# Local attention: exponentials and masks one tile earlier, two additions sooner, the gate function at the end of the second tile

### What is the reference?

```python
def attn_layer(x, Wqkv, qs, ksc, Wo):
    q, k, v = jnp.split(x @ Wqkv, 3, -1)
    ...
    q = l2norm(q) * qs
    k = l2norm(k) * ksc
    q = q * cos * scale + rotate_half(q) * sin * scale
    k = k * cos * inv + rotate_half(k) * sin * inv
    out = local_attention(q, k, v)
    return out.transpose(0, 2, 1, 3).reshape(b, n, INNER) @ Wo

def local_attention(q, k, v):
    ...
    sim = jnp.einsum('bhwie,bhwje->bhwij', bq, bk2) * QK_SCALE
    sim = jnp.where(mask, -jnp.finfo(sim.dtype).max, sim)
    attn = jax.nn.softmax(sim, -1)
    out = jnp.einsum('bhwij,bhwje->bhwie', attn, bv2)

def ffn_layer(x, g, bln, W1, b1, W2, b2):
    xn = (x - mu) / jnp.sqrt(var + 1e-05) * g + bln
    a, gate = jnp.split(xn @ W1 + b1, 2, -1)
    return a * jax.nn.gelu(gate, approximate=False) @ W2 + b2
```

### Which lines change?

ScalarE: the exponentials of an even tile are taken at the end of the odd tile before it, ahead of the copy of the projected output, and the mask of the following odd tile is written right behind them; the odd tiles keep their exponentials at their start. The gate function (`gelu`, three activations' worth of rows in two instructions, with a table load before and one behind) moves from the middle of tile 2, behind `copy_probs`, to the end of tile 1, behind `copy_projected`. In tile 0 the last projection copy goes ahead of the copies of the heads. VectorE: in tile 3 the second addition of the feed-forward output, and in tile 0 the addition of the rotated queries, go ahead of the softmax's maximum and subtraction.

```diff
@@ -862,7 +862,8 @@
                 for tt in range(TILES):
                     ahead = not (final and tt + 1 >= TILES)
                     further = not (final and tt + 3 >= TILES)
-                    exps(g, tt)
+                    if tt % 2 == 1:
+                        exps(g, tt)
                     if ahead:
                         copy_turned(g, tt + 1, 0)
                     if further:
@@ -880,6 +881,7 @@
                     if ahead:
                         copy_turned(g, tt + 1, 2)
                         copy_turned(g, tt + 1, 3)
+                    if ahead and tt % 2 == 1:
                         write_mask(g, tt + 1)
                     if further:
                         copy_qkv(g, tt + 3, 3, PROJECTION_BANK[tt][3], True)
@@ -888,8 +890,6 @@
                     copy_probs(g, tt, final)
                     if feed and tt == 0:
                         square_centred(g)
-                    if feed and tt == 2:
-                        gelu(g)
                     if feed and tt == 1:
                         copy_gate(g, 0, 0)
                     if further:
@@ -904,14 +904,19 @@
                         rnorm(g, tt + 3)
                     if feed and tt == 1:
                         copy_gate(g, 2, 1)
-                    copy_heads(g, tt, 0)
                     if further and tt == 0:
                         copy_qkv(g, tt + 3, 5, PROJECTION_BANK[tt][5], True)
+                    copy_heads(g, tt, 0)
                     copy_heads(g, tt, 1)
                     if further and tt > 0:
                         copy_qkv(g, tt + 3, 5, PROJECTION_BANK[tt][5], True)
                     if tt % 2 == 1:
+                        if ahead:
+                            exps(g, tt + 1)
+                            write_mask(g, tt + 2)
                         copy_projected(g, tt // 2)
+                    if feed and tt == 1:
+                        gelu(g)
                     if reload and tt == 0:
                         load_projection(l, 2)
             first = call * DEPTH * BODIES
@@ -926,6 +931,8 @@
                     for c in range(4):
                         copy_turned(first, 0, c)
                 rnorm(first, tt)
+            exps(first, 0)
+            write_mask(first, 1)
             body(0, 0, False, False)
             for l in range(0, DEPTH - 1):
                 for b in range(1, BODIES):
@@ -1031,13 +1038,15 @@
                         add_down(g, b, 0, 1)
                     if further:
                         norms(g, tt + 3)
+                    if feed and tt == 3:
+                        add_down(g, b, 1, 1)
+                    if nearer and tt == 0:
+                        add_rotated(g, tt + 2)
                     if ahead:
                         softmax_shift(g, tt + 1)
-                    if feed and tt == 3:
-                        add_down(g, b, 1, 1)
                     if feed and tt == 2:
                         gated(g, 0, 1)
-                    if nearer:
+                    if nearer and tt > 0:
                         add_rotated(g, tt + 2)
                     if feed and tt == 2:
                         gated(g, 1, 1)
```

### What does the profiler show before the change?

How to read it: one execution, slowest core, us unless ns; L and a number is a source line. 1 busy time by engine, 2 the same in 40 slices (tenths; PEclk the granted TensorE clock), 3 DMA queues, 4 the chain that set the end, 5 groups by cost and what they waited for, 6 DMA issues and landing times. The chain is left out here.

```text
span 5717.0 us, 161595 instructions
## 1 busy us (share of the span) xinstructions
PE 4567.5 (80%) x67664; PEld 2793.7 (49%) x67664; DVE 4160.6 (73%) x6571; ACT 4225.4 (74%) x8543; POOL 2652.0 (46%) x1155
## 2 busy tenths in 40 slices
PE   1000599999999999886666699999999999959888
PEld 0000366666666666532222366666666666625554
DVE  6889677777777777666556577777777777756766
ACT  4664477877777777648888677777787777738878
POOL 0000466666666666313443566566666666500430
PEclk6555799999999999977667799999999999979999
DMA  1000222222222222100000122222222222200000
GB/s 55 1 1 0 65 57 69 60 72 62 71 60 70 60 72 61 43 14 1 0 0 0 36 59 67 62 67 65 68 66 68 63 68 63 57 10 1 4 4 8
DMA packets 181291, 247.76 MB, mean 43 GB/s; under 512 B 52077, under 2 KB 80233, under 8 KB 180073
## 3 DMA queue, kind: packets, MB, share of 16 engines
q1 hardware_dynamic: 176264, 221.95, 15.6%
q10 hardware_dynamic: 4320, 15.73, 1.0%
HBM read 43.50 MB, written 5.24 MB: 9 GB/s over the span
## 5 line engine op out<-in xcount | busy, mean ns | idle before, releaser
L402 PE MATMUL PS<-arena 128*128 128x512 f32 x2304 | 1205.2, 620 | 58.3 <-DVE arena L1018 24.5
L1094 POOL TENSOR_TENSOR lns<-arena 128x1024 f32<-128x1024 f32 x192 | 542.2, 2824 | 831.0 <-DVE arena L980 440.9
L1094 POOL TENSOR_TENSOR arena<-arena 128x1024 f32<-128x1024 f32 x192 | 630.1, 3282 | 472.2 <-DVE arena L980 472.2
L969 DVE TENSOR_REDUCE arena<-arena 128x32 f32<-128x2048 f32 x192 | 438.9, 2286 | 462.6 <-ACT arena L769 462.6
L1097 POOL TENSOR_TENSOR lnc<-arena 128x1024 f32<-128x1024 f32 x192 | 548.9, 2859 | 0.0
L2489 POOL TENSOR_TENSOR arena<-arena 128x1024 f32<-128x1024 f32 x128 | 297.1, 2356 | 467.3 <-ACT arena L2320 467.3
L464 PEld LDWEIGHTS PS<-arena 64*64 64x64 f32 x24576 | 393.5, 135 | 238.4 <-issue 235.2
L402 PEld LDWEIGHTS PS<-arena 128*128 128x128 f32 x2304 | 367.6, 191 | 286.3 <-issue 93.6
L768 ACT ACTIVATE arena<-PS 128x512 f32<-128x512 f32 x768 | 479.8, 625 | 20.4 <-PE PS L402 10.2
L769 ACT ACTIVATE arena<-PS 128x512 f32<-128x512 f32 x768 | 484.6, 631 | 0.0
L1097 POOL TENSOR_TENSOR arena<-arena 128x1024 f32<-128x1024 f32 x192 | 479.7, 2499 | 0.0
(11 more groups left out here) (277 smaller groups left out, 10784.6 us busy)
## 6 DMA issues: line engine op xcount, KB each, us to landing
arena<-arena SPq DMA_DIRECT2D x2880, 64.0 KB, 2.0
arena<-in_L_ffn_Wqkv ACTq DMA_DIRECT2D x30, 512.0 KB, 4.1
arena<-in_L_ffn_Wo SPq DMA_DIRECT2D x48, 128.0 KB, 2.9
scratch<-arena SPq DMA_DIRECT2D x4, 1024.0 KB, 4.7
arena<-scratch SPq DMA_DIRECT2D x4, 1024.0 KB, 7.8
arena<-in_L_ffn_W SPq DMA_DIRECT2D x12, 341.0 KB, 3.2
arena<-in_L_ffn_Wqkv SPq DMA_DIRECT2D x6, 512.0 KB, 4.9
arena<-in_ffn_scales SPq DMA_DIRECT2D x12, 128.0 KB, 3.3
```

What stands on the lines that cost most here:

```text
L402: pe.matmul(PS[:, QKV + bank, :], xs[uu % 2][:, par * P:(par + 1) * P], w, start=True, stop=True).then_inc(qkv_ready, 1)
L969: dve.tensor_reduce(nrm[:, 3, :], h3(sq), AX_X, ALU.add).then_inc(norm2_own, 1)
L1094: pool.tensor_tensor(halves(heads(t2)), halves(heads(raws[par]))[:, :, ::-1, :], sine, ALU.mult)\
```

### How fast was the old version?

| what | before |
| --- | --- |
| median of three runs | 5736.77 us (5723.56 to 5736.94) |
| the profiled execution: its own time, its span | 5720.09 us, 5717.0 us |
| busy share of the span: PE, ACT, DVE, POOL | 80%, 74%, 73%, 46% |
| mean granted clock of TensorE | 0.889 |
| one body, 1802.00 to 1874.78 us, PE busy | 72.78 us, 70.11 us |
| its tile 2 (1802.00 to 1819.38): length, PE, ACT, DVE busy | 17.38, 16.44, 16.50, 13.92 us |
| its tile 3 (1819.38 to 1838.84) | 19.46, 18.73, 11.93, 15.02 us |
| then tile 0 (1838.84 to 1855.82) | 16.98, 15.98, 15.25, 12.13 us |
| then tile 1 (1855.82 to 1874.78) | 18.96, 18.96, 13.73, 15.80 us |

### Faster or slower?

Run time went up by 1.5%.

The changed kernel takes 5816.57 us, median of four runs (5809.91 to 5822.13), against 5733.0 us before, also of four (5723.56 to 5736.94): a ratio of 1.0148, with a 95% interval of 1.0129 to 1.0166. It is slower by 84 us.

A forecast was written before the change was run, and what follows sets the result against it. TensorE was taken to set the pace, busy 70.11 of 72.78 us. 2.75 - 0.3 - 1.73 = +0.72 us by body, +33 us in 46 bodies with a gate, less 3 us in first bodies: 5768 us, range 5730 to 5800 us.

The forecast's parts named there:

- The forecast sum: Per body with a gate: TensorE's new wait, less what comes back, less the waits won, +0.72 us.
- 2.75 - 0.3: Tile 2: TensorE stands still about 2.75 us for the first turned queries; 0.3 us comes back behind the scores.
- the waits for the second addition, the mask and the turned keys: TensorE's waits that the new order can remove: 0.73, 0.38 and 0.62 us by body, at most 1.73 us.
- The term for the turned keys: TensorE's wait for copies of turned keys can go with the even tiles' earlier exponentials and masks: 9.9 / 16 = 0.62 us.
- The way to the other side: Tile 2, paced by ScalarE, shortens later waits until 1 us of shift is left: -0.7 us by body, about 5703 us.

### Why was the prediction right and wrong?

**The direction was right, the size was not.** The forecast was 5768 us, with 5730 to 5800 us as its range; measured was 5816.57 us. A body is the unit of four tiles that the kernel repeats; 46 bodies work off a gate. The forecast sum was +0.72 us by body, and the bodies of the changed kernel are longer by 2.0 us.

**The main cause was forecast.** The prediction said that the gate function, put between the copy of the projected output and the first copy of turned queries, would hold ScalarE for 4.17 us and TensorE for about 2.75 us. In the trace of the changed kernel ScalarE is held from 1829.64 to 1833.81 us, and TensorE stands still for 2.68 or 2.69 us in tile 2 of each of the 22 bodies read. That this place is what makes the kernel slower is shown: with the gate function alone put back into the middle of tile 2 the kernel took 0.9834 of the time before (5623.77 us beside 5720.78 us), and with the gate function alone moved it took 1.0433 (5967.65 us). So within the change the new place costs a factor of 1.0148 / 0.9834 = 1.032, and the rest of the change gains.

**The step that failed is the price of that wait: "2.75 - 0.3".** It counted the wait as time alone and let 0.3 us of it come back. Nothing came back, and the wait had a second price. Behind it TensorE's granted clock fell to 0.50, and a projection that takes 1.02 us took 1.75 us. When three matmuls were added to fill the wait, the clock stayed at 1.00, tiles 2 and 3 fell from a median of 39.61 to 38.29 us in the shortest bodies (38.6 us in the median), and the whole kernel's ratio from 1.0148 to 1.0096. With the gate function in its old place they take 35.30 us. So the term was 39.61 - 35.30 = 4.3 us in place of 2.45 us: 38.29 - 35.30 = 3.0 us for the wait and 39.61 - 38.29 = 1.3 us for the clock (3.3 and 1.0 us if the medians are compared). The two bodies of the changed kernel in which the clock did not fall bear this out: they take 38.30 and 38.67 us. That the wait cost more than its 2.69 us is in part that ScalarE was still late afterwards: with the wait filled, TensorE waited another 0.17 us for the copies of the next keys. The low clock leaves more work undone than 1.3 us (9.16 us at a clock of 0.81 lose 1.74 us). That 0.17 us does not appear where the clock is low, which explains a part of the difference; the rest is not shown.

**The gains were mis-sized the other way.** The forecast took the waits for the second addition, the mask and the turned keys as an upper bound, 1.73 us by body. With the gate function in its old place the new order gains 2.30 us: 1.54 us in tiles 2 and 3, 0.76 us in tiles 0 and 1. The waits for the addition and the mask went as said. The term for the turned keys, 0.62 us, was wrong twice: in a steady body this wait is 0.43 us, since the 9.9 us that were divided hold longer waits in the last body of the call, and it is 0.43 us still with the new order. So it was not the exponentials that made TensorE wait there. What made up for it are waits that were left out, though the prediction's own numbers, 72.78 us with TensorE busy for 70.11, leave 2.67 us of idle time: TensorE's gap in the heads of tile 2 (0.29 us), the wait for the gated values (0.22 us) and the one for the normalised input of the feed-forward layer (0.29 us). All three are gone in the body shown with the gate function put back. In the lists of waits over the last two thirds of the first call the first two shrank and did not vanish (4.6 to 1.8 us and 8.7 to 6.7 us). Which of the moves took each of them away is not shown.

**The sum with the measured terms** is 4.3 - 2.3 = +2.0 us by body. That it meets the measured 2.0 us is no check of its own, as all its terms are differences of the same distances; what the runs add is the split into place, wait, clock and new order. Over the 46 bodies with a gate 2.0 us are 92 us, against 95 us between the two profiled executions and 84 us between the medians, whose ratio's interval is 74 to 95 us.

**The way to the other side** was that a lighter tile 2 would let all but 1 us of the shift come back. It did not: with the gate function put back TensorE is idle for only 0.17 of the 35.30 us of tiles 2 and 3, so behind the wait there was no slack left to shorten. Added up from the 5736.77 us before, the prediction's own terms give 5767 us and, for this way, 5700 us, where it wrote 5768 and 5703 us; nothing hangs on that.

### What carries over to other kernels?

A long block on a helper engine belongs where the bounding engine has work queued for its whole length; here TensorE had some 2 us of work queued behind the projection of the outputs (it ran dry at 1831.79 us, the block began at 1829.64 us) against a block of 4.17 us, while in the middle of the tile the same block left it idle for 0.17 us in two tiles. When a change puts a new wait on TensorE, price it by the wait and by the granted clock behind it, and look at the clock column of the stretch behind a wait before you call a slow matmul a slow operand. Take a change of several moves apart: here the new order of exponentials, masks, copies and additions gained 1.7%, and the gate function's new place lost 3.2%.

### What did the runs show of the hardware?

A wait of 2.69 us of TensorE was followed by a fall of the granted clock to 0.50 in 20 of 22 bodies, though TensorE was busy ahead of it and behind it; in two bodies the same wait left the clock at 1.00. Where the fall came, the matmuls were back at full clock within about 5 us of the wait's end (in the body at 1834.48 us by 1837.83 us). With three matmuls that filled the wait the clock stayed at 1.00 in all 22 bodies.

The load of ScalarE's tables in front of the gate function took 1.283 us in all 48 cases of the changed kernel. In the body read, the next instruction started within 0.02 us of the end of each load, so the block of the gate function is 2 x 1.28 us of loads and 1.6 us of work. The Trainium skill, page ScalarE: Activation LUTs, section What ACT_TABLE_LOAD costs, gives the same 1283 ns for the load, and adds a drain of about 1380 ns to each switch. In this trace the load starts 0.01 us behind the end of the copy in front of it, and no such drain shows. An estimate by the page's total of 2.66 us a switch would make the block about 6.9 us; it measured 4.17 us, and the measurement decides.
